# GpSimd's mask argument in a windowed attention: its start moved from the logits to the probabilities of three tiles ago

**Profile.** One profiled execution on the slowest core, in us unless ns is written; L12 is line 12 of the kernel. 1 busy time (PEld: TensorE's weight loads), 2 busy tenths in 40 slices (PEclk: granted clock), 3 DMA queues, 4 the chain that ended last, 5 costly groups with the idle time before them and its releaser, 6 DMA issues.

```text
span 903.2 us, 17549 instructions; the slowest of 8 cores (886.1 to 903.2 us)
## 1 busy us (share of the span) xinstructions
PE 775.3 (86%) x5808; PEld 378.2 (42%) x5808; DVE 654.7 (72%) x838; ACT 583.0 (65%) x819; POOL 370.6 (41%) x265
## 2 busy tenths in 40 slices
PE   0796999997982566888889999999999999999998
PEld 0343444443541455533333444444444444444443
DVE  2396499986867999488887767767667988885422
ACT  1395888985983556677777776676666766767200
POOL 1042132331439652077777644344343444444100
PEclk9999899997995555799999999999999999999999
DMA  8964244441339943289864532523425325242792
GB/s 180 195 98 117 58 107 117 97 94 36 59 73 137 174 104 75 56 189 211 176 176 139 179 102 75 152 92 86 157 78 141 98 82 164 72 149 72 217 333 91
DMA packets 80936, 113.06 MB, mean 125 GB/s; under 512 B 7728, under 2 KB 56880, under 8 KB 80592
## 3 DMA queue, kind: packets, MB, share of 16 engines
q1 hardware_dynamic: 62752, 83.48, 30.8%
q0 software_dynamic: 15072, 25.23, 18.4%
q10 hardware_dynamic: 3024, 3.24, 1.1%
HBM read 116.15 MB, written 29.39 MB: 161 GB/s over the span
## 4 chain that ended last, share of the span: by engine, by line
PE 43%; DMA 4%; issue 4%; DVE 4%; ACT 2%; SPq 0%; DVEq 0%; ACTq 0%
PE PA L958 22%; PE PB L305 15%; PE PT L941 3%; PE PA L305 3%; DMA out<-xe 2%; DMA xe<-res 2%; DVE ghi L992 2%; DVE att L1043 1%; ACT ghi L1078 1%; ACT att L1084 1%; DVE hm L1036 1%; DVE yq L996 0%; ACT ix L1060 0%; SPq L866 0%; ACT glo L1075 0%
## 5 line engine op out<-in xcount | busy, mean ns | idle before, releaser
L1105 POOL TENSOR_TENSOR ghi<-ghi,glo 128x512 f32<-128x512 f32 x128 | 184.4, 1441 | 242.8 <-ACT ghi L1078 242.7
L305 PE MATMUL PB<-xnT,w1t 128*128 128x512 bf16 x768 | 181.4, 379 | 3.6 <-DVE hm L1036 3.6
L393 POOL TENSOR_TENSOR sv<-sv,bmean 128x1024 f32<-128x1024 f32 (+1 forms) x33 | 62.6, 1914 | 184.1 <-DVE bvar L442 184.1
L1060 ACT ACTIVATE ix<-PB,b1i 128x512 bf16<-128x512 f32 x96 | 65.9, 687 | 104.6 <-PE PB L305 74.7
L992 DVE SCALAR_TENSOR_TENSOR ghi<-hm,ghi 128x512 f32<-128x512 int32 x128 | 130.8, 1022 | 0.0
L1036 DVE SCALAR_TENSOR_TENSOR hm<-PB,b1s,ix 128x512 int32<-128x512 f32 x96 | 72.1, 751 | 64.8 <-ACT ix L1060 59.0
L958 PE MATMUL PA<-w2t,hidA 128*128 128x512 bf16 x496 | 118.1, 379 | 0.0
L305 PEld LDWEIGHTS PB<-xnT,w1t 128*128 128x128 bf16 x768 | 74.7, 98 | 95.4 <-issue 5.9
L996 DVE SCALAR_TENSOR_TENSOR yq<-glo,ghi 128x512 int32<-128x512 f32 x128 | 97.9, 765 | 0.2
L1075 ACT ACTIVATE glo<-ix,cg 128x512 f32<-128x512 bf16 x128 | 90.9, 710 | 0.3
L1078 ACT ACTIVATE ghi<-ix,cg 128x512 f32<-128x512 bf16 x128 | 90.8, 709 | 0.0
(11 more groups left out here) (115 smaller groups left out, 1227.2 us busy)
## 6 DMA issues: line engine op xcount, KB each, us to landing
w2t<-w2b SPq DMA_DIRECT2D x98, 256.0 KB, 3.0
xr<-xm SPq DMA_DIRECT2D x16, 512.0 KB, 7.1
w2b<-w POOLq DMA_DIRECT2D x16, 512.0 KB, 6.3
w1t<-w POOLq DMA_DIRECT2D x8, 1024.0 KB, 12.4
xe<-xm SPq DMA_DIRECT2D x32, 256.0 KB, 4.1
res<-att SPq DMA_DIRECT2D x32, 256.0 KB, 4.5
w2big<-w2b SPq DMA_DIRECT2D x14, 512.0 KB, 11.7
vw<-v_s SPq DMA_DIRECT2D x32, 192.0 KB, 3.8
```

The costliest lines, as they stand in the source:

```text
L305: ins = pe.matmul(ps1(g), w1t[:, (i // 4) * 4096 + kc * 512 + (i % 4) * 128:(i // 4) * 4096 + kc * 512 + (i % 4 + 1) * 128], xnT[:, kc * T ...
L393: gp.tensor_tensor(s, s, m.unsqueeze(2).broadcast_to([np_, H, D]), ALU.subtract).then_inc(p_c, 1)
L1060: a.activation(ix[g % 3][:], ps1(g), AF.Identity, bias=b1i[:, g % FC:g % FC + 1], scale=1.0).then_inc(f_ix, 1)
L1105: gp.tensor_tensor(ghi[g % 3][:], ghi[g % 3][:], glo[g % 3][:], ALU.subtract).then_inc(f_dg, 1)
```

**Timings so far.**

| what | before |
|---|---|
| median of 3 runs | 901.68 us |
| profiled execution, its own time | 904.73 us |
| its span, slowest core (core 3) | 903.2 us |
| spans of the 8 cores | 886.1 to 903.2 us |
| busy, share of the span | PE 86%, DVE 72%, ACT 65%, POOL 41% |
| granted TensorE clock, mean of core 3 | 0.932 |

**Computes.**

```python
xn = layernorm(x)                                   # x: (4, 4096, 1024)
# attention: 16 heads of 64, window of 17 tokens
q = ln(silu(xn @ Wq)); k = ln(silu(xn @ Wkv[:, :C])); v = silu(xn @ Wkv[:, C:])
wp = silu(xn @ Wwin + bwin)
width = sigmoid(wp[..., :16]) * 8 + 0.5
sharp = sigmoid(wp[..., 16:]) * 9.5 + 0.5
scores[w] = (q . k shifted by w - 8) * SCALE        # w = 0..16, rel = |w - 8|
soft_mask = sigmoid((width - rel) * sharp)
attn = softmax(scores - (1 - soft_mask) * 10000)
a = silu((sum_w attn[w] * v shifted) @ Wout)
# ffn: quantized h = xn @ w1 + b1, piecewise-linear gelu, @ w2 + b2 (1024 -> 4096 -> 1024)
return x + a + ffn(xn)
```

**Modification.** GpSimd's wait in `mask_arg` for tile n (n of 3 and above) counts the probabilities `pn` written, in place of the logits `lg`. Both waits are for tile n-3. VectorE writes the probabilities of n-3 as the last step of the round in which it made the logits of n-2.

```diff
         def mask_arg(gp, n):
             if n >= 3:
-                gp.wait_ge(c_lg, n - 2)
+                gp.wait_ge(c_pn, n - 2)
             hs = slice(n * H, (n + 1) * H)
             graw.step(gp.tensor_tensor(hj(dm[n % 3]), cR[:].unsqueeze(1).broadcast_to([128, H, WK]),
                                        over_j(width[:, hs]), ALU.subtract))
```

**Predicted.** VectorE was taken to bound attention: 13.0 us of stretching by GpSimd, less 3 to 4 us more waiting for tanh and 1 us of remaining overlap, left about 8.5 us, giving 893.2 us, range 889.0 to 898.0.

**Outcome.** New time over old: 0.9962, so close to no change.

The median went from 903.82 us to 900.31 us, 23 runs of each (the 901.68 us that the forecast started from is the median of the first three runs of the kernel before); the ratio is 0.9962, with a 95% interval of 0.9945 to 0.9978. The change gives about 3.5 us, less than half of what was forecast.

The account below looks back on a forecast made before the run.

Parts of the forecast that it names:

- GpSimd stretches two of VectorE's steps: VectorE in attention: shift 9.2 us and probabilities 3.8 us too long beside GpSimd, 13.0 us in all.
- GpSimd's pair of operations would end about 0.1 us into the shift: Attention round: GpSimd's pair, started about 0.95 us earlier, ends about 0.1 us into VectorE's shift instead of 1.05 us.
- the later mask is still in time: Attention: mask finished a whole round later, still some 1.6 us before its logits, enough for the 0.83 us tanh.
- the term for what the shorter rounds would cost: Attention: VectorE waits 3 to 4 us more for ScalarE's tanh, behind the copy of TensorE's output; 3.6 us already.
- the later blocks of the program pass the gain on: After attention: the later blocks, with TensorE busy throughout, should pass on the gain of about 8.5 us.
- The rival by which the late mask would make the kernel slower: Attention: late mask holds ScalarE's exp behind tanh, 0.5 us in each of 13 rounds, about 908 us; slower 0.04.

**Why the prediction saw the gain and missed its size.**

The change starts GpSimd's two mask operations behind VectorE's probabilities, so that they lie beside its logits and reductions instead of its shift. The prediction was 893.2 us, 889.0 to 898.0; measured were 900.31 us, 3.5 us faster than before instead of 8.5.

The main cause of the small gain is a stage behind the one that was costed: VectorE became faster, and TensorE then stood still, because the next block of its program came late while GpSimd's five 1 MB weight loads went through the DMA engines. The runs show that the loads bring on the stalls; that these are late blocks of the program is inferred, as said below. From the first to the last logits the changed kernel takes 85.6 us in the mean of the cores and 89.1 us before. With these loads cut to an eighth it takes 76.1 us, and the kernel before, cut in the same way, 86.5 us. So the loads cost 2.6 us before and 9.5 us after, and of a gain of 10.4 us 6.9 were given back.

Point by point:

- That GpSimd stretches two of VectorE's steps, the shift (the logits less their maximum) and the probabilities, for 13.0 us in the stage, was right: 12.4 us of it went when the overlap went (shift 1,537 to 1,002 ns, probabilities 1,221 to 949 ns). The reductions, with one input, and the logits, one of whose operands lies in PSUM, keep 0.94 to 0.95 us beside GpSimd. The Trainium skill, "SBUF — State Buffer", "Who interferes with whom", has this as a lock: a VectorE operation with two SBUF inputs and a GpSimd operation that reads SBUF exclude each other. The trace agrees: the shift, with two SBUF inputs, took 1.86 us beside GpSimd's second operation and 0.96 us where GpSimd was done.
- That GpSimd's pair of operations would end about 0.1 us into the shift was right (0.18 us in a round without trouble), and so was that the later mask is still in time: with the loads cut to an eighth the logits wait 2.4 us in all for tanh on core 1. The mask is later by nearly two rounds, though, and not by one as the prediction has it: in the timelines GpSimd ended 13.2 us ahead of the logits that use the mask before, and 1.9 us ahead in a round without trouble after (1.6 us was forecast).
- The step that failed is the term for what the shorter rounds would cost, "3 to 4 us more" of waiting for tanh. In the mean of the cores the logits waited 5.0 us more for tanh (4.4 to 9.4 us; between the slowest cores 11.3 us, 3.6 to 14.9), and a wait that the prediction had at nothing came with it, 3.2 us for TensorE's scores: 8.2 us in all. The prediction took the wait for ScalarE's order, tanh behind the copy of TensorE's output, and did not ask what held up the copy. After the change it was TensorE standing still inside groups of matmuls, for up to 6.3 us at a time on the slowest core; before, 1.8 of the 4.4 us stayed when the loads were cut, so over half came from the loads there too. With the loads cut on both sides the wait for tanh rises only from 1.8 to 2.6 us in the mean of the cores. The shorter round also leaves TensorE less slack: with cut loads it waits 38.0 us for the probabilities in the stage before the change and 26.9 us after it (core 4, the slowest, and core 1). That a late block used to fall into that slack, and now goes on through the copy and tanh, or through the scores, to VectorE, is the reading that fits; no run tests it by itself.
- That the later blocks of the program pass the gain on was right: the stretch from the first to the last logits lost 3.5 us in the mean of the cores of one profiled execution, the time 3.5 us, and with the loads cut 10.4 and 10.7 us.
- The rival by which the late mask would make the kernel slower did not come about: with the loads cut the mask is as late, and its rounds take 4.88 to 5.41 us (6.04 us once, in the last round of one core).

That the stalls are late instructions rests on three things: no wait stands in the program where they occur; they come every 256 instructions; and ten more transposes ahead of them moved those in the value matmuls by ten matmuls on all cores. That the weight loads make the blocks late rests on the cut loads, with which no stall inside a group was longer than 1.0 us. The Trainium skill, "Runtime: NRT & Kernel Launch", "Instruction fetch mechanics", says that programs are fetched in blocks of 16 KiB, 256 instructions, by a DMA queue of their own. The trace agrees in size and count: 48 packets of some 16 KB on an instruction queue, and a break every 256 instructions. The page also calls the cost of a block mostly hidden; here it is up to 6.3 us where 1 MB loads are under way, and the measurement decides.

Open is how a block is held up among the weights' packets. By an estimate from the queue's share of the DMA engines' time a packet of instructions took about 1 us with the full loads (0.9% of 16 engines in 52 us, 8 packets) and with the cut ones (1.3%, 10 packets), so the delay would lie ahead of the transfer. Open is also why three cores (1, 2 and 4, with 87.8 to 90.3 us) lost all of the gain in the profiled execution while the others took 82.4 to 84.5 us. Issuing the last four loads 5 to 7 us earlier gave 896.88 us, ratio 0.9947, within the intervals no different from the change alone.

**What to carry to other kernels.**

Before a shorter round is counted as a gain, look at every engine of the round for stalls whose releaser is "issue" in the middle of a group: they may be waits that the old round half hid. Here a round of 5 us used up more than 256 instructions of TensorE, and the large loads issued in that stage competed with its own program. The test is cheap: cut the bytes of the loads, keep the number of loads, and see whether the stalls go.

**What was not expected of the hardware.**

In the changed kernel TensorE stood still for up to 6.3 us on the slowest core, by the reading above for one 16 KB block of instructions, while the 1 MB loads of attention took 13.1 us (median of four) and 14.3 us from issue to landing. With the loads at 128 KB no such stall stayed in that core's value matmuls.
